# A buffer of its own for x, the last result regrouped by TensorE, and a deeper first round of W_dec's ring

**Trace summary.** The page is one execution under the profiler, slowest core; times in us unless marked ns, Lnnn a source line. Parts: engine busy times, 40 slices in busy tenths (PEclk is TensorE's granted clock), DMA queues, the critical chain, the costliest instruction groups (busy, mean ns, idle before and its releaser), DMA issues.

```text
span 728.5 us, 19053 instructions
## 1 busy us (share of the span) xinstructions
PE 666.5 (91%) x7582; PEld 556.1 (76%) x7582; DVE 536.9 (74%) x1240; ACT 490.2 (67%) x1156; POOL 175.3 (24%) x322
## 2 busy tenths in 40 slices
PE   6988887999899998999998999999999989998766
PEld 6666656788788887888887888887888878887655
DVE  0615905879789795979796788888897969796943
ACT  2862735878677775969685678787777778693540
POOL 5042055040402222221304031312222222222020
PEclk9999999999999999999999999999999999999889
DMA  8979776563553627182816354544536372816041
GB/s 237 318 191 288 214 209 169 149 191 115 156 151 116 189 81 225 37 230 69 241 44 184 115 165 141 153 154 135 172 116 190 88 220 58 247 51 189 10 131 58
DMA packets 73864, 112.82 MB, mean 155 GB/s; under 512 B 14260, under 2 KB 39940, under 8 KB 71728
## 3 DMA queue, kind: packets, MB, share of 16 engines
q1 hardware_dynamic: 63568, 85.43, 38.6%
q0 software_dynamic: 10208, 26.18, 13.9%
HBM read 40.26 MB, written 20.97 MB: 84 GB/s over the span
## 4 chain that ended last, share of the span: by engine, by line
PE 60%; ACT 12%; DMA 9%; SPq 8%; DVE 5%; POOL 4%; issue 3%; DVEq 0%; ACTq 0%; POOLq 0%
PE Wp L498 19%; PE Wp L653 14%; PE Gp L598 7%; DMA arena<-in_x_dram 5%; SPq L311 5%; PE Gp L681 4%; PE Wp L608 3%; ACT arena L852 3%; ACT hi L824 3%; PE Wp L575 3%; PE Wp L694 2%; ACT hi L875 2%; SPq L338 2%; PE Gp L704 2%; DMA arena<-arena 2%
## 5 line engine op out<-in xcount | busy, mean ns | idle before, releaser
L400 POOL DMA_DIRECT2D arena<-arena x114 | 66.0, 586 | 343.7 <-ACT arena L852 319.2
L653 PE MATMUL Wp<-hi,w_hi 128*128 128x512 f32 x256 | 101.5, 397 | 13.8 <-DVE lo L1090 7.7
L1072 DVE SCALAR_TENSOR_TENSOR lo<-Wp,par,hi 128x128 fp32r<-128x128 f32 x240 | 65.8, 343 | 60.5 <-ACT hi L824 60.5
L852 ACT ACTIVATE arena<-Wp,bias,par 128x128 f32<-128x128 f32 x240 | 87.9, 456 | 21.9 <-PE Wp L498 19.9
L653 PE MATMUL Wp<-lo,w_hi 128*128 128x512 f32 x256 | 101.0, 395 | 0.0
L653 PE MATMUL Wp<-hi,w_lo 128*128 128x512 f32 x256 | 101.0, 394 | 0.0
L498 PE MATMUL Wp<-hi,w_hi 128*128 128x512 f32 x240 | 95.0, 396 | 0.0
L498 PE MATMUL Wp<-hi,w_lo 128*128 128x512 f32 x240 | 93.5, 390 | 0.0
L498 PE MATMUL Wp<-lo,w_hi 128*128 128x512 f32 x240 | 93.5, 389 | 0.0
L1090 DVE SCALAR_TENSOR_TENSOR lo<-arena,par,hi 128x128 fp32r<-128x128 f32 x256 | 71.4, 345 | 22.9 <-ACT hi L875 22.8
L875 ACT ACTIVATE hi<-arena,par 128x128 fp32r<-128x128 f32 x256 | 81.3, 402 | 5.6 <-DMA arena<-arena 3.8
(11 more groups left out here) (113 smaller groups left out, 1134.5 us busy)
## 6 DMA issues: line engine op xcount, KB each, us to landing
arena<-arena POOLq DMA_DIRECT2D x258, 64.0 KB, 3.1
arena<-in_x_dram SPq DMA_DIRECT2D x16, 1024.0 KB, 6.1
out_dram<-arena SPq DMA_DIRECT2D x64, 256.0 KB, 3.9
arena<-arena SPq DMA_DIRECT2D x254, 64.0 KB, 2.6
arena<-in_L_cond_W_dec_dram SPq DMA_DIRECT2D x64, 240.0 KB, 6.3
arena<-kp POOLq DMA_DIRECT2D x34, 256.0 KB, 5.9
arena<-kp SPq DMA_DIRECT2D x30, 256.0 KB, 5.1
u_scratch<-arena SPq DMA_DIRECT2D x4, 1024.0 KB, 7.9
```

Of the source, the lines that this page charges most:

```text
L400: pool.dma_start(group(kq, q, k), group(kn, k, q)).then_inc(k_moved_pool, 16)
L653: last = pe.matmul(w_bank(m), a[1][:, i, m * P:(m + 1) * P], b[:, i, :], start=(i == 0 and n == 0), stop=(i == KT - 1 and n == 2))
L852: last = act.activation(kn_v[:, m, q, :], w_bank(m)[:, q * N:(q + 1) * N], ACT.Identity, bias=bias[:, 0, m:m + 1], scale=factor(t + 1, DK, ...
L1072: last = dve.scalar_tensor_tensor(out=lo[:, i, c], in0=w_bank(i)[:, c], scalar=factor(n, SK, i, q), in1=hi[:, i, c].bitcast(f32), op0=ALU. ...
```

**Old kernel.**

| what | value |
|---|---|
| median of 3 runs | 725.99 us (718.68 to 731.22) |
| the profiled execution | 730.25 us, span 728.5 us |
| TensorE busy | 666.5 us, 91% of the span |
| VectorE, ScalarE, GpSimd busy | 74%, 67%, 24% |
| mean granted clock of TensorE | 0.977 |
| TensorE's products waiting for x, by the list of waits | 9.4 us in 7 waits, longest 3.1 |
| loads of x, from issue to landing | 6.1 us, median of 16 |
| TensorE on two chunks of W_dec (16 products) | 1.84 us |

**Task.**

```python
def modulated_linear(x, s, aff_w, aff_b, w, b):
    style = s @ aff_w.T + aff_b
    w_mod = w[None] * style[:, None, :]
    demod = rsqrt(sum(w_mod * w_mod, axis=2) + 1e-8)
    return einsum('bni,boi->bno', x, w_mod * demod[:, :, None]) + b

kx = modulated_linear(x, s, k_aff_w, k_aff_b, k_w, k_b).reshape(B, N, 16, 32)
A = softmax(einsum('bnhd,bnjd->bnhj', kx, kx) / sqrt(32))     # over heads, token by token
att = einsum('bnhj,bnjd->bnhd', A, kx).reshape(B, N, 512)
x = x + modulated_linear(att, s, o_aff_w, o_aff_b, o_w, o_b)
U = (s @ W_dec + b_dec).reshape(B, 513, 30)
param = einsum('bik,kj->bij', U, V)
x = x + einsum('bsd,bde->bse', x, param[:, :-1]) + param[:, -1][:, None, :]
```

**Change tried.** x gets the buffer that the regrouped K had, and the regrouped K shares one with the probabilities; so K's moves now wait for the transposed probabilities, and the load of x for the group after next no longer does: it is issued at the start of a round. The attended result of the last round is regrouped by 16 small products with the identity and four evictions, instead of 16 moves. W_dec's first twelve chunks have a place each, and six chunks instead of four stand between K's tiles in round 0. U's four stores have a semaphore each, and the second of each pair is issued first. In the last output group ScalarE evicts two of four blocks instead of one.

```diff
-        kq = cut(2048)
+        xtok = cut(2048)
...
-        xtok = pr
+        kq = pr
...
         NC = 8
+        NX = 4
+        wc = [... for a, slots in ((p_diag, NC), (vt, 2), (k_diag[:, 4096:6144], 2)) for n in range(slots)]
...
-            return n % NC
+            return n if n < NC + NX else (n - NC - NX) % NC
...
             def body(t, r, nxt, cur, prev):      # SyncE's queue
+                if prev and t < T - 2:
+                    load_x(t + 2)
                 if nxt and prev:
                     sp.wait_ge(act_k, 4 * (t + 2))
-                    sp.wait_ge(dve_kp, t + 1)
                     for n in range(KS):
+                        if n % 8 == 0:
+                            sp.wait_ge(dve_turned, 2 * t + n // 8 + 1)
                         k, q = n // Q, n % Q
                         sp.dma_start(group(kq, q, k), group(kn, k, q)).then_inc(k_moved, 16)
-                if t < T - 2:
-                    sp.wait_ge(dve_turned, 2 * (t + 1))
-                    sp.wait_ge(pe_t, 4 * (t + 2))
-                    sp.dma_start(xtok_v, x[Q * (t + 2):Q * (t + 3)].rearrange("q n f -> n q f")).then_inc(x_in, 16)
...
-                if cur:
+                if nxt:                           # the moves of the attended result
                     sp.wait_ge(act_aq, 4 * (t + 1))
...
             pool.wait_ge(pe_w, 8)
-            pool.memset(k_diag[:, 4096:8192], 0.0).then_inc(zeroed, 1)
+            pool.memset(k_diag[:, 6144:8192], 0.0).then_inc(zeroed, 1)
+            pool.wait_ge(pe_u, 12)
+            pool.memset(k_diag[:, 4096:6144], 0.0).then_inc(zeroed, 1)
...
-                    k_projection(2, 3)            # TensorE, round 0
+                    k_projection(2)
+                    if not prev:
+                        u_chunk(CH + 4)
+                        u_chunk(CH + 5)
+                    k_projection(3)
...
+                    if cur and not nxt:           # TensorE, last round
+                        for q in range(Q):
+                            p = slice(D * q, D * (q + 1))
+                            for k in range(4):
+                                last = pe.matmul(w_bank(q)[D * k:D * (k + 1), :], ident[p, p], group(aq, q, k),
+                                                 start=True, stop=True)
+                            last.then_inc(pe_an, 1)
...
-                    if nxt:                       # VectorE, ahead of the softmax's subtraction
-                        dve.wait_ge(pe_t, 4 * (t + 2))
+                    if not prev:
+                        dve.wait_ge(st_u[1], 16)
+                    elif not later(t):
+                        dve.wait_ge(st_u[3], 16)
+                    dve.wait_ge(dve_kp, t + 1)
```

More of the change, by code:

```diff
@@ L151, in cond_resid_kernel @@
         w_in = [k_diag[:, 2048 * n:2048 * (n + 1)].rearrange("p (t i) -> p t i", t=KT) for n in (2, 3)]
-        w_sq = [a.rearrange("p (t o) -> p t o", t=KT) for a in (turned, vt)]
+        w_sq = [turned.rearrange("p (t o) -> p t o", t=KT)] * 2
         CI = 8
@@ L158, in cond_resid_kernel @@
         NC = 8
-        wc = [p_diag[:, 4 * CC * n:4 * CC * (n + 1)].rearrange("p (m h c) -> p m h c", m=ST, h=2)
-              for n in range(NC)]
+        NX = 4
+        wc = [a[:, 4 * CC * n:4 * CC * (n + 1)].rearrange("p (m h c) -> p m h c", m=ST, h=2)
+              for a, slots in ((p_diag, NC), (vt, 2), (k_diag[:, 4096:6144], 2)) for n in range(slots)]
         u_raw = arena[:, at[0] - 4096:at[0] - 4096 + P * K]
@@ L180, in cond_resid_kernel @@
         ld_w = [sem("ld_wk"), sem("ld_wo")]
-        ld_wc = [sem(f"ld_wc{n}") for n in range(NC)]
-        st_u = [sem("st_u0"), sem("st_u1")]
+        ld_wc = [sem(f"ld_wc{n}") for n in range(NC + NX)]
+        st_u = [sem(f"st_u{n}") for n in range(4)]
         cleared_ident, made_ident, made_own, padded = (
@@ L208, in cond_resid_kernel @@
         pe_hilo = sem("pe_hilo")
+        pe_an, act_an, dve_an = sem("pe_an"), sem("act_an"), sem("dve_an")
         act_hi, act_xtb, act_k, act_v, act_exp, act_aq, act_ahi, act_z, act_y, act_bp = (
@@ L245, in u_bank, with y_by_act @@
             return w_bank(2 + n % 2) if n < CH else g_bank(n % 2)
+        def y_by_act(t):
+            return 2 if t == T - 1 else 1
         def y_there(eng, t, b):
-            if b == 0:
-                eng.wait_ge(act_y, t + 1)
+            if b < y_by_act(t):
+                eng.wait_ge(act_y, t + 1 + b)
             else:
-                eng.wait_ge(dve_y, 3 * t + b)
+                eng.wait_ge(dve_y, 3 * t + b + 1 - y_by_act(t))
         def group(a, part, col):
@@ L285, in _, with load_x @@
             sp.dma_start(w_in[1], o_w.rearrange("(t p) i -> p t i", p=P)).then_inc(ld_w[1], 16)
-            for n in range(4, 8):
+            for n in range(4, 10):
                 load_chunk(n)
-            sp.wait_ge(pe_t, 4)
-            sp.dma_start(xtok_v, x[Q:2 * Q].rearrange("q n f -> n q f")).then_inc(x_in, 16)
-            for n in range(8, 24):
+            sp.wait_ge(pe_w, 4)
+            for n in range(10, 12):
+                load_chunk(n)
+            def load_x(n):
+                sp.wait_ge(pe_t, 4 * n)
+                sp.dma_start(xtok_v, x[Q * n:Q * (n + 1)].rearrange("q n f -> n q f")).then_inc(x_in, 16)
+            load_x(1)
+            for n in range(12, 24):
                 load_chunk(n)
@@ L294, in store_u @@
                 sp.wait_ge(dve_u, 16 * (it // 2 + 1))
-                sp.dma_start(u_dram[:, :, it, :, :].rearrange("t p q k -> p t q k"), us[it]).then_inc(st_u[it // 2], 16)
+                sp.dma_start(u_dram[:, :, it, :, :].rearrange("t p q k -> p t q k"), us[it]).then_inc(st_u[it], 16)
+            store_u(1)
             store_u(0)
-            store_u(1)
+            load_x(2)
             for n in range(24, 2 * CH):
@@ L302, in body @@
             def body(t, r, nxt, cur, prev):
+                if prev and t < T - 2:
+                    load_x(t + 2)
                 if nxt and prev:
                     sp.wait_ge(act_k, 4 * (t + 2))
-                    sp.wait_ge(dve_kp, t + 1)
-                    if not later(t):
-                        sp.wait_ge(st_u[1], 32)
                     for n in range(KS):
+                        if n % 8 == 0:
+                            sp.wait_ge(dve_turned, 2 * t + n // 8 + 1)
                         k, q = n // Q, n % Q
                         sp.dma_start(group(kq, q, k), group(kn, k, q)).then_inc(k_moved, 16)
-                if t < T - 2:
-                    sp.wait_ge(dve_turned, 2 * (t + 1))
-                    sp.wait_ge(pe_t, 4 * (t + 2))
-                    sp.dma_start(xtok_v, x[Q * (t + 2):Q * (t + 3)].rearrange("q n f -> n q f")).then_inc(x_in, 16)
                 if nxt:
@@ L325, in body @@
                 if not prev:
+                    store_u(3)
                     store_u(2)
-                    store_u(3)
-                if cur:
+                if nxt:
                     sp.wait_ge(act_aq, 4 * (t + 1))
@@ L338, in body @@
                         sp.dma_start(group(an, k, q), group(aq, q, k)).then_inc(a_moved, 16)
+                if cur:
                     if prev:
@@ L342, in body @@
                     else:
-                        sp.wait_ge(st_u[0], 32)
-                        sp.wait_ge(st_u[1], 32)
+                        for it in range(4):
+                            sp.wait_ge(st_u[it], 16)
                     sp.dma_start(ust[:, :, :, :], u_dram[t]).then_inc(u_in, 16)
@@ L381, in _ @@
             pool.wait_ge(pe_w, 8)
-            pool.memset(k_diag[:, 4096:8192], 0.0).then_inc(zeroed, 1)
-            pool.wait_ge(zeroed, 2)
+            pool.memset(k_diag[:, 6144:8192], 0.0).then_inc(zeroed, 1)
+            pool.wait_ge(pe_u, 12)
+            pool.memset(k_diag[:, 4096:6144], 0.0).then_inc(zeroed, 1)
+            pool.wait_ge(zeroed, 3)
             pool.wait_ge(dve_kp, 1)
@@ L392, in body @@
                     pool.wait_ge(act_k, 4 * (t + 2))
[L393 to L397, removed]
+                    pool.wait_ge(dve_turned, 2 * t + 1)
                     for n in range(KS if prev else 0, 16):
+                        if n in (8, KS):
+                            pool.wait_ge(dve_turned, 2 * t + 2)
                         k, q = n // Q, n % Q
@@ L570, in turn_x @@
                         elif n == 2:
-                            pe.wait_ge(dve_u, 32)
+                            pe.wait_ge(dve_u, 2 * (13 + i))
                         elif i < 3:
@@ L641, in bank_free @@
                             pe.wait_ge(act_v, 4 * t + m + 1)
+                        else:
+                            pe.wait_ge(act_an, 2)
+                            pe.wait_ge(dve_an, 2)
                     def part_ready(i):
@@ L667, in body @@
                 if not prev:
-                    for n in range(CH + 4, 2 * CH):
+                    for n in range(CH + 6, 2 * CH):
                         u_chunk(n)
@@ L863, in attended_hi @@
                 def attended_hi(i):
```

(34 more changed lines are left out.)

**Forecast.** The prediction took TensorE, busy for 91% of the span, to bound the kernel. Its terms summed as 726 - 14 (rounds) - 3 (end) + 2 (start) = 711 us, range 702 to 719.

**Outcome.** New time over old: 1.0157, so slower.

The changed kernel takes 734.3 us (median of 6 runs, 733.17 to 737.8), the kernel before 726.57 us (median of 6): a ratio of 1.0157, with a 95% interval of 1.0106 to 1.0208. The ratio leaves out the slow runs, two of the six of the kernel before (730.84 and 731.22 us), so it is larger than the quotient of the medians. The changed kernel is slower; the forecast was 711 us. Its profiled execution took 737.8 us, 3.5 us above its median, and has a span of 735.0 us; the one profiled before took 730.25 us, 3.7 us above its median, with a span of 728.5 us.

What follows compares the result with a forecast made beforehand.

Steps and rivals of the forecast that it cites:

- strongest way to slower: Whole span: with TensorE's gaps closed, granted clock falls to 0.8 in six more 18.2 us slices, costing 22 us; about 733 us.
- The step on x's loads: Thirteen steady rounds: x's own buffer lets its load issue some 20 us earlier, removing 14 of about 18 us of waits.
- The step that dismissed K's moves: Each round: K's moves also wait for transposed probabilities, ending about a microsecond after K; K's copy comes later still, cost nothing.
- The step on the start: Start: two more chunks (1.84 us) before K's last tile delay GpSimd's moves; with U's store wait, 2 us lost.
- The step on the end: End: regrouping on TensorE with four evictions cuts the gap before the last projection from 10.7 to about 7.5 us, saving 3.

**Why the prediction was wrong.**

**The main cause of the slowdown is a step that the prediction did not have.** It counted two more chunks of W_dec ahead of K's last tile as 1.84 us in the start, and put the effect on the rounds behind it at nothing: 37.1 us each. But to get the chunks between them, the change projects K's last two tiles one after the other instead of in one interleaved pass, and this split, needed in round 0 alone, holds in all rounds. K's projection reads its input as rounded parts, hi and lo, in four slices. The split delays the release of the first slice from the 30th to the 39th of the projection's 48 products, 9 times 0.227 us or 2.0 us. The attended result is rounded into those same buffers, so its parts are late, and TensorE stands idle ahead of the output projection, in two waits in every round. The round grew from 37.1 to 38.8 us; thirteen times 1.7 us is 22 us. Shown by three runs: with the split kept for round 0 alone, the changed kernel took 713.8 us instead of 734.3, inside the forecast of 702 to 719; the kernel before with nothing but the split took 743.3 us instead of 724.5; and with the split confined to round 0 and only ScalarE's waits for the release moved later, the kernel took 729.8 us.

Why 2.0 us could not hide: with the pass in one piece ScalarE begins rounding the attended result 6.9 us into K's projection. One slice takes 1.3 us on ScalarE and 1.14 us on VectorE, so the first was ready about 9.4 us in, some 1.5 us before K's products ended at 10.9. With 8.9 us the first slice is ready half a microsecond late. Then VectorE has 1.14 us of softmax between its first and second slice, and TensorE, through with the six products of the first, waits again. In one round of the profile these two waits are 0.55 and 0.60 us, as they stand in the list of TensorE's instructions (L672 is the output projection, L904 and L1127 the rounding):

```profile
341.80 0.47 PE L672 MATMUL Wp<-hi,w_hi 128*128 128x512 f32 x1 [0.55 <-ACT hi L904]
...
344.03 0.47 PE L672 MATMUL Wp<-hi,w_hi 128*128 128x512 f32 x1 [0.60 <-DVE lo L1127]
```

The list counts a wait from the modelled end of the product before, so these two come to less than the starts show. By the starts, K's 48 products, begun at 330.33, would have ended at 341.2 (10.9 us later), 0.6 us before the first row, and six products of 0.227 us after the first row end at 343.16, 0.9 us before the second. With 0.3 us for the 42 products behind it (9.80 us instead of 42 times 0.227) that makes the 1.7 us by which the round grew.

**That the prediction's strongest way to slower ended near 733 us is luck.** The prediction put 22 us on a granted clock of 0.8 in six more slices of the span, with TensorE's gaps closed. The mean granted clock is 0.978 where it was 0.977, and 1.00 in all six stretches of the rounds from 166 to 650 us.

**The step on x's loads was right in kind; its size stays open.** It said that x in a buffer of its own takes 14 us of waits out of the thirteen rounds. With the split confined to round 0 the rounds took 483.1 us, where 500.6 had been measured before: 17.5 us less, between two profiled executions, and TensorE's list shows no wait for x in the rounds. But the execution profiled before took 730.25 us, 5.8 us above the median of 724.5 that the same kernel had beside this run. By the medians the whole kernel with the split confined gained 10.7 us, where the prediction's terms (14 in the rounds, 3 at the end, 2 lost at the start) make 15. With the start 2.3 us longer and the end 1.8 us shorter, as profiled, that leaves about 11 us for the rounds, an estimate. Part of the 17.5 us is also clock: in the kernel before the granted clock was 0.98 in three of six stretches from 166 to 650 us, 234 us long together, and with the split confined it is 1.00 in all six; 0.02 of 234 us is some 5 us, an estimate. In the changed kernel the same gain was there and was given back, with 6.8 us on top: 507.4 - 483.1 = 24.3 us lie between the profiled rounds of the two kernels that differ in the split alone (20.5 us between their medians).

**The step that dismissed K's moves held, nearly.** The moves that regroup K now wait for the transposed probabilities; it said that they start about a microsecond later, which costs nothing. With the split confined to round 0 TensorE's scores wait for K's placement 2.5 us in all, four times. In the changed kernel it was 5.5 us in six waits, and some of its rounds took 39.3 to 39.9 us, because VectorE transposes the probabilities after rounding the late parts. Most of that is a consequence of the same release, since it shrinks when the release is put back. It is a small share of the loss: five rounds, 0.5 to 1.1 us above 38.8 us each.

**The step on the start had the right sum by luck, for a wrong reason.** It said that two more chunks make GpSimd's moves of K later and the start 2 us longer. The start was 1.9 us longer, but those moves came 2.9 us earlier, at 96.37 instead of 99.30. That fits with the larger first round of W_dec's ring: TensorE's wait for its chunks fell from 4.3 to 0.7 us. GpSimd's moves in the changed kernel, and behind them TensorE's instructions (L700 the product with the probabilities, L672 the output projection), both in order of time:

```profile
96.37 7.84 POOL L412 DMA_DIRECT2D arena<-arena  x16 [36.59 <-ACT arena L878]
```

```profile
113.94 6.34 PE L700 MATMUL Gp<-arena 128*32 128x128 f32 x128 [7.16 <-DVE arena L1221]
...
144.06 0.77 PE L672 MATMUL Wp<-hi,w_hi 128*128 128x512 f32 x1 [2.92 <-ACT hi L904]
144.62 0.63 PE L672 MATMUL Wp<-lo,w_hi 128*128 128x512 f32 x1
145.05 0.63 PE L672 MATMUL Wp<-hi,w_lo 128*128 128x512 f32 x1
```

TensorE was through with the chunks early, then had nothing to do for 7.16 us, and ran the product with the probabilities in 6.34 us, where the rounds show 3.63. At 144.06, after another gap of 2.92 us, it began the output projection at 0.43 us from product to product instead of 0.23. So the earlier start was lost to TensorE's clock. No run tested the start by itself, but another execution speaks for it. The kernel with the split confined to round 0 and ScalarE's waits moved later has the same round 0, and its chain behind it reads (L674 the output projection, L610 the scores):

```profile
144.87 9.77 PE Wp L674 x42
...
164.36 3.69 PE Gp L610 x126
```

Here the last 42 products of the output projection took 9.77 us, as they do in the rounds, and the scores of the steady rounds began at 164.36, 3.4 us earlier than in the changed kernel and 1.5 us earlier than in the kernel before.

**The step on the end was right in kind.** Regrouping the last result by TensorE was to replace queued moves; it said that the gap ahead of the last output projection shrinks from 10.7 to 7.5 us. It measured 710.83 - 702.58 = 8.25 us, 2.5 us saved instead of 3. But the projection behind it then took 13.95 us instead of 12.99, so 1 us of it went back in this execution (with ScalarE's waits moved, the same projection took 12.77 us); the end as a whole is 2.2 us shorter, with ScalarE's second eviction.

**What to carry to other kernels.**

When a loop's order is changed to fit something in between, look at what the loop releases, not only at what it computes: the same products in another order can let go of an input later, and whoever writes into that buffer next inherits the delay. Ask of each change whether it holds in every round or only in the one that it was made for; here one condition was worth 20 us of 734 (713.8 with it). A stretch without a wait on the busiest engine has a slack that can be worked out (here 1.5 us of 10.9), and a change that eats more than that shows up in every round.

**What was not expected of the hardware.**

A lower clock of TensorE behind a wait took back what the start of the changed kernel had gained. Granted clock and busy time of the changed kernel, by stretch (us from the start; length; busy us of each engine; clock; share of the DMA engines; GB/s):

```profile
113.90:121.00 7.10, 7.06 (x134) 6.89 (x135) 4.40 (x13) 4.23 (x6) 0.76 (x2) 0.61 0.54 143
...
144.00:168.00 24.00, 23.71 (x261) 19.43 (x265) 18.26 (x50) 16.22 (x39) 9.14 (x17) 0.87 0.46 128
```

In the 7.1 us behind the gap of 7.16 us the granted clock was 0.61 on average, that is for most of it the lower level, 1.2 GHz, although TensorE was busy throughout; from 121 to 130 us it was back at 1.00. The gap of 2.92 us before 144.06 was followed by 0.87 over the next 24 us, with the slow products at its start. The Trainium skill, in "TensorE: Matmul & The Clock Gate", section "What's actually happening", says that the throttled state is the default and that activity releases it; this trace agrees, with 0.61 behind the longer gap and 1.00 once TensorE had been at work. The gap alone does not tell what follows: at the same place a wait of 2.67 us was followed by the slow products in the kernel with the split confined, and one of 2.65 us by products at full pace when ScalarE's waits were moved as well. The waits of about half a microsecond ahead of the output projection in the rounds of the changed kernel cost no clock: all six stretches from 166 to 650 us show 1.00.

The regrouping of the last result by TensorE is cheap. The chain of the changed kernel at the end:

```profile
702.58 0.87 PE Wp L713 x32
...
705.35 1.07 PE Wp L733 x32
...
707.80 1.88 DVE arena L1270 x3
709.68 1.06 DVE lo L1127 x4
```

The sixteen products (L733, 32 in the trace) took 1.07 us, where eight moves on each of two queues and the landing of the last had taken from 695.1 to 702.6. The gap as a whole shrank by no more than 2.5 us. What now stands ahead of the last projection is VectorE's 1.88 us of evictions of the result before, which it does ahead of the rounding.
